# First sequence's input tiles transposed on TensorE, V tiles on two bank pairs, and a reordered VectorE queue in an eight-core transformer kernel

## What was changed

For the first sequence the 16 normalised tiles are transposed by TensorE (8 transposes of 128 x 128 into one of the banks 6 and 7, one eviction by ScalarE) instead of by a DMA; the projections then use banks 0 to 5 and run content before rotary, and the loads of weights and biases are issued in another order. For both sequences the last V tiles alternate between the bank pairs 6, 7 and 4, 5, with two of them ahead of the bias matmul. In every attention the mask of a step is put behind the next step's scores, and the reciprocal of the sums is made in four parts; in the first sequence's first attention ScalarE evicts one of the two output banks. The ternary pass yields between its two halves.

```diff
@@ -493,10 +493,14 @@
     k.want = False
 
 
-def emit_late_consts(k):
-
+def emit_biases(k):
     d = k.d
     k.t_const = [k.dma(ap, d[n], k.landing()) for n, ap in k.bias.items()]
+
+
+def emit_late_consts(k):
+
+    d = k.d
     k.t_const.append(k.dma(k.nb, d["l1f_nb"], k.landing()))
     k.t_i16 = k.dma(k.i16[0:16, :], d["c_ident"][0:16, 0:16], k.landing())
     k.t_ec = k.dma(k.ec, d["c_ec"], k.landing(), q=k.gp)
@@ -593,7 +597,8 @@
     return k.memset(k.gp, v, 1.0, after)
 
 
-def emit_attention(k, tag, causal, bias_of, bias_tok, q_tok, k_tok, v_tok, finish, rate):
+def emit_attention(k, tag, causal, bias_of, bias_tok, q_tok, k_tok, v_tok, finish, rate,
+                   act_copy=False):
 
     pt = [v3(k.bf(PT_KB + 2 * i, 1024), 2, 512) for i in range(3)]
     stg = [k.f32(STG_KB + 4 * i, 1024) for i in range(2)]
@@ -635,11 +640,15 @@
                     after=[tok, bias_tok(qb), pt_free[j]])
         s[0].free = [e]
         s[1].free = [e]
+        p_tok[i] = e
+
+    def emit_mask(i):
+
+        qb, c, kt, off, last = steps[i]
         if causal and kt >= 4 * qb:
-            dd = pt[j][:, :, off:off + 128]
+            dd = pt[i % 3][:, :, off:off + 128]
             tri = dims(k.tri, [[0, 2], [1, 128]])
-            e = k.tt(k.dve, dd, dd, tri, ALU.mult, [e, k.t_tri])
-        p_tok[i] = e
+            p_tok[i] = k.tt(k.dve, dd, dd, tri, ALU.mult, [p_tok[i], k.t_tri])
 
     def emit_pv(i):
         qb, c, kt, off, last = steps[i]
@@ -656,7 +665,11 @@
             return
         par = state["npair"] % 2
         state["npair"] += 1
-        w0 = k.copy(k.dve, stg[par][:, 0:512], k.ps(k.ob[0].idx), [tok, stg_free[par]])
+        if act_copy:
+            w0 = k.activ(stg[par][:, 0:512], k.ps(k.ob[0].idx), AF.Identity,
+                         after=[tok, stg_free[par]])
+        else:
+            w0 = k.copy(k.dve, stg[par][:, 0:512], k.ps(k.ob[0].idx), [tok, stg_free[par]])
         w1 = k.copy(k.dve, stg[par][:, 512:1024], k.ps(k.ob[1].idx), [tok, stg_free[par]])
         k.ob[0].free = [w0]
         k.ob[1].free = [w1]
@@ -672,7 +685,7 @@
         state["sum_toks"] += [s0, s1]
         state["evac"] += [a, b]
         if c == 7:
-            state["late"] = [3, qb, state["sum_toks"], state["evac"]]
+            state["late"] = [3, qb, state["sum_toks"], state["evac"], 0]
             state["sum_toks"] = []
             state["evac"] = []
 
@@ -687,31 +700,39 @@
 
     def emit_recip():
 
-        n, qb, toks, evac = state["late"]
+        n, qb, toks, evac, part = state["late"]
         if n > 0:
             state["late"][0] -= 1
             return
-        state["late"] = None
-        while k.zone["rec_used"]:
-            k.idle()
-        k.zone["rec_used"] = True
-        rec = k.rec[0:16, :]
+        if part == 0:
+            while k.zone["rec_used"]:
+                k.idle()
+            k.zone["rec_used"] = True
+
+        cols = slice(part * 128, (part + 1) * 128)
 
         def frec(e):
             with k.nc.allow_low_precision(reason="recip"):
-                return e.reciprocal(rec, sums)
+                return e.reciprocal(k.rec[0:16, cols], sums[:, cols])
         r = k.dve.put(frec, [toks, k.zone["rec"]])
+        if part < 3:
+            state["late"][4] += 1
+            return
+        state["late"] = None
         k.zone["sum"] = [r]
         k.side.add(finish(qb, r, evac))
 
     for i in range(len(steps)):
         emit_s(i)
+        if i >= 1:
+            emit_mask(i - 1)
         if i >= 2:
             emit_pv(i - 2)
         if state["late"]:
             emit_recip()
         rs, rb = rate(steps[i][0], i)
         k.tick(0.55 + 0.55 * (512 - steps[i][3]) / 512, rs, rb)
+    emit_mask(len(steps) - 1)
     emit_pv(len(steps) - 2)
     emit_pv(len(steps) - 1)
     while state["late"]:
@@ -800,10 +821,14 @@
         st["w"][name] = (v, tok)
     st["wload"] = wload
     at = A_KB[seq]
+    if seq == 0:
+
+        k.identb = k.bf(113, 128)
+        k.t_identb = k.dma(k.identb, d["c_ident"], k.landing(), q=k.gp)
+        wload("l0_wq", at["wq"], 8, 256)
+        yield
+        wload("l0_wkv", at["wkv"], 8, 256)
     wload("l0_wqr", at["wqr"], 8, 256)
-    yield
-    if seq == 0:
-        st["wstart"] = [st["x3"]]
     st["cosb"] = k.bf(at["cos"], S)
     st["sinb"] = k.bf(at["sin"], S)
     st["cos"] = k.dma(st["cosb"], d["c_cos"], land(k, "cos"), st["wstart"],
@@ -811,10 +836,11 @@
     st["sin"] = k.dma(st["sinb"], d["c_sin"], land(k, "sin"), st["wstart"],
                       q=k.gp)
     wload("l0_wkr", at["wkr"], 8, 256)
-    wload("l0_wq", at["wq"], 8, 256)
-    wload("l0_wkv", at["wkv"], 8, 256)
     if seq == 0:
         emit_late_consts(k)
+    else:
+        wload("l0_wq", at["wq"], 8, 256)
+        wload("l0_wkv", at["wkv"], 8, 256)
     wload("l0_wqc", at["wqc"], 2, 896)
 
 
@@ -840,7 +866,6 @@
         x_tok[t] = k.dma(xs[i], x[tile_rows(t), :], xl[i], xfree[i])
     for t in range(4):
         load(t)
-    st["x3"] = x_tok[3]
     live = []
 
     def tile(t):
@@ -856,8 +881,21 @@
         if t + 4 < NT:
             load(t + 4)
         yield
-        w = k.dmat(k.XT[:, :, tile_rows(t)], xb[i], bl[i], [a, start])
-        bfree[i] = [w]
+        if seq == 0:
+
+            yield from k.pause(1.5)
+            b = k.bank[6 + t % 2]
+            for dc in range(8):
+                ds = slice(dc * 128, (dc + 1) * 128)
+                tok = k.tr(k.psbf(b.idx)[:, ds], xb[i][:, ds], k.identb,
+                           [a, k.t_identb, b.free] if dc == 0 else (), dc == 7)
+            w = k.activ(k.XT[:, :, tile_rows(t)], v3(k.psbf(b.idx), 8, 128), AF.Identity,
+                        after=[tok])
+            b.free = [w]
+            bfree[i] = [tok]
+        else:
+            w = k.dmat(k.XT[:, :, tile_rows(t)], xb[i], bl[i], [a, start])
+            bfree[i] = [w]
         st["xin"][t] = w
         live.remove(t)
 
@@ -879,7 +917,8 @@
         k.side.add(head)
         first = emit_a_weights(k, 0)
         next(first)
-        while k.astate["xin"][2] is None:
+        emit_biases(k)
+        while k.astate["xin"][3] is None:
             k.idle()
         next(first, None)
     st_ = k.astate
@@ -894,7 +933,7 @@
     k.xpool = []
     cq = v3(k.bf(129, 2 * S), 2, S)
     ckv = v3(k.bf(137, 2 * S), 2, S)
-    state = {"n": 0, "ring": list(k.bank)}
+    state = {"n": 0, "ring": k.bank[0:6] if seq == 0 else list(k.bank)}
 
     def group(lhs, rhs, nk, after):
         b = state["ring"][state["n"] % len(state["ring"])]
@@ -906,11 +945,7 @@
         return b, tok
     tq = {}
     rope_free = [[], []]
-    for nq in range(NQB):
-        while any(xin[t] is None for t in range(4 * nq, 4 * nq + 4)):
-            k.idle()
-        cs = slice(nq * 512, (nq + 1) * 512)
-        xts = [xin[t] for t in range(4 * nq, 4 * nq + 4)]
+    def rotary(nq, cs, xts):
         for name, bname, dst in (("l0_wqr", "l0_bqr", k.Q), ("l0_wkr", "l0_bkr", k.K)):
             wv_, wt = w[name]
             bs = []
@@ -932,7 +967,10 @@
             a = k.activ(dst[:, 7, cs], t1, AF.Gelu, after=[a3, start])
             rope_free[i] = [a]
             tq[(bname, nq)] = a
-            tr_done = a3
+            state["tr"] = a3
+        return tok
+
+    def content(nq, cs, xts):
         for name, bname, dst in (("l0_wq", "l0_bq", cq), ("l0_wkv", "l0_bkv", ckv)):
             wv_, wt = w[name]
             for oc in range(2):
@@ -943,7 +981,15 @@
                             after=[tok, k.t_const, start])
                 b.free = [a]
                 tq[(bname, nq)] = a
-                pe_stage1 = tok
+        return tok
+    for nq in range(NQB):
+        while any(xin[t] is None for t in range(4 * nq, 4 * nq + 4)):
+            k.idle()
+        cs = slice(nq * 512, (nq + 1) * 512)
+        xts = [xin[t] for t in range(4 * nq, 4 * nq + 4)]
+        for part in ((content, rotary) if seq == 0 else (rotary, content)):
+            pe_stage1 = part(nq, cs, xts)
+        tr_done = state["tr"]
         if seq == 0 and nq == 1:
             k.bg.add(emit_quant_all(k))
     k.drain()
@@ -958,11 +1004,12 @@
                                         [tq[("l0_bqr", nq)] for nq in range(4)]])
     wvv, wvt = w["l0_wv"]
     vtoks = []
+    vslots = [(k.bank[6], k.bank[7])]
 
     def v_tile():
         t = len(vtoks)
-        s = (k.bank[6], k.bank[7])
-        ps = k.ps(6, 2)
+        s = vslots[t % len(vslots)]
+        ps = k.ps(s[0].idx, 2)
         for half in range(2):
             hs = slice(half * 512, (half + 1) * 512)
             for kc in range(2):
@@ -1031,13 +1078,16 @@
     m2 = k.ts(k.dve, nmax[0], nmax[0], k2, None, ALU.mult, after=[m1])
     m3 = k.tt(k.dve, v3(pr16, 4, 16), dims(nmax[0], [[1, 4], [0, 16]]),
               dims(k.i16[0:16, :], [[0, 4], [1, 16]]), ALU.mult, [m2, k.t_i16])
+
+    vslots.append((k.bank[4], k.bank[5]))
+    while len(vtoks) < NT - 3:
+        v_tile()
     tok = k.mm(k.ps(0)[:, 0:64], k.ones[0:16, :], pr16, True, True,
```

(9 more changed lines are left out.)

## What the kernel has to compute

```python
x = x + _layernorm(_L0_attn_ref(_layernorm(x), ...))   # block A, causal
x = x + _layernorm(_L0_ffn_ref(_layernorm(x), ...))    # block B, ternary weights
x = x + _layernorm(_L1_attn_ref(_layernorm(x), ...))   # block C
x = x + _layernorm(_L1_ffn_ref(_layernorm(x), ...))    # block D

def _L0_attn_ref(x, ...):                  # S=2048, E=1024, H=16, HD=64
    cq = _gelu(x @ wq + bq);    q_c = cq @ wqc + bqc;   q_r = x @ wqr + bqr
    ckv = _gelu(x @ wkv + bkv); k_c = ckv @ wkc + bkc;  k_r = x @ wkr + bkr
    v = (ckv @ wv + bv)
    q_r = _apply_rope(q_r, cos, sin);   k_r = _apply_rope(k_r, cos, sin)
    q = _gelu(concatenate([q_c, q_r]));  k = _gelu(concatenate([k_c, k_r]))
    scores = jnp.where(causal, -inf, q @ k.T / 8)
    return softmax(scores) @ v @ wo + bo
```

## Where the time went without the edit

| | |
|---|---|
| time, median of 3 runs | 5199.13 us (5186.46 to 5839.49) |
| profiled execution: time / span of its slowest core | 5190.64 us / 5188.8 us |
| PE (TensorE matmul) busy | 4666.3 us, 90% |
| DVE (VectorE) busy | 2223.3 us, 43% |
| ACT (ScalarE) busy | 2424.9 us, 47% |
| POOL (GpSimd) busy | 1110.9 us, 21% |
| idle of PE before L190 matmuls | 504.5 us |
| chain that ended last | PE 75%, DVE 11%, DMA 5%, ACT 4% |

### One profiled run, no edit

One profiled execution on the slowest core, in us unless ns is written; L12 is line 12 of the kernel. 1 busy time (PEld: TensorE's weight loads), 2 busy tenths in 40 slices (PEclk: granted clock), 3 DMA queues, 4 the chain that ended last, 5 costly groups with the idle time before them and its releaser, 6 DMA issues.

```text
span 5188.8 us, 56602 instructions; the slowest of 8 cores (5160.5 to 5188.8 us)
## 1 busy us (share of the span) xinstructions
PE 4666.3 (90%) x20932; PEld 1793.4 (35%) x20932; DVE 2223.3 (43%) x3647; ACT 2424.9 (47%) x2779; POOL 1110.9 (21%) x1127
## 2 busy tenths in 40 slices
PE   5788787999999998999998898999999998899999
PEld 2222233444422222444443222444442222244444
DVE  4787754454113343311464554555411334331135
ACT  2466651232398886111224787233239888611121
POOL 1037742233111100012110101334310110001210
PEclk9678898999999999999999899999999999999999
DMA  8646545334223321200260212533320112130002
GB/s 182 168 161 195 188 163 154 111 117 112 50 47 81 63 84 57 87 25 1 61 183 16 68 56 78 173 106 125 103 50 11 54 41 80 49 96 25 1 33 90
DMA packets 318183, 459.50 MB, mean 89 GB/s; under 512 B 194014, under 2 KB 216352, under 8 KB 308192
## 3 DMA queue, kind: packets, MB, share of 16 engines
q1 hardware_dynamic: 290160, 414.62, 25.8%
q0 software_dynamic: 27760, 41.26, 5.1%
HBM read 368.46 MB, written 98.70 MB: 90 GB/s over the span
## 4 chain that ended last, share of the span: by engine, by line
PE 75%; DVE 11%; DMA 5%; ACT 4%; issue 3%; POOL 2%; SPq 1%; DVEq 0%; ACTq 0%; POOLq 0%
PE pall L190 75%; ACT arena L201 4%; DVE arena L217 3%; DVE arena L214 2%; DVE arena L204 2%; DMA arena<-l0f_wfcT 1%; DMA arena<-arena 1%; POOL arena L208 1%; DVE cols L536 1%; DVE cols L537 1%; DVE cols L221 1%; DMA arena<-x_in 1%; DMA arena<-l0f_w2T 1%; SPq L233 1%; DMA arena<-wfc_scr 1%
## 5 line engine op out<-in xcount | busy, mean ns | idle before, releaser
L190 PE MATMUL pall<-arena 128*128 128x512 bf16 (+6 forms) x20908 | 4662.7, 385 | 504.5 <-DVE arena L204 105.4
L190 PEld LDWEIGHTS pall<-arena 128*128 128x128 bf16 (+4 forms) x20908 | 1789.2, 100 | 3371.6 <-issue 1884.6
L201 ACT ACTIVATE arena<-pall,cols 128x1024 bf16<-128x1024 f32 (+1 forms) x2032 | 1926.2, 1022 | 1084.9 <-PE pall L190 1062.7
L201 ACT ACTIVATE arena<-pall 128x512 bf16<-128x512 f32 (+1 forms) x432 | 278.3, 644 | 1305.3 <-PE pall L190 1305.0
L204 DVE TENSOR_TENSOR arena<-arena 128x512 f32<-128x512 f32 (+4 forms) x740 | 519.2, 706 | 651.3 <-ACT arena L201 591.5
L204 POOL TENSOR_TENSOR arena<-arena 128x512 f32<-128x512 f32 (+1 forms) x472 | 549.5, 1164 | 1031.7 <-ACT arena L201 624.8
L204 POOL TENSOR_TENSOR cols<-cols 128x1 f32<-128x1 f32 (+2 forms) x282 | 190.3, 675 | 1855.8 <-DVE cols L208 1551.7
L217 DVE CAST arena<-pall 128x512 bf16<-128x512 f32 (+1 forms) x160 | 119.1, 744 | 668.1 <-PE pall L190 667.9
L217 DVE COPY arena<-pall 128x512 f32<-128x512 f32 (+1 forms) x258 | 165.2, 682 | 428.5 <-PE pall L190 427.1
L217 POOL CAST arena<-arena 64x512 bf16<-64x512 f32 (+1 forms) x136 | 84.0, 618 | 907.6 <-DVE arena L217 846.0
L208 POOL TENSOR_SCALAR arena<-arena,cols 128x512 bf16<-128x512 f32 x128 | 227.6, 1789 | 45.5 <-DMA arena<-l0f_wfcT 21.8
(11 more groups left out here) (55 smaller groups left out, 588.1 us busy)
## 6 DMA issues: line engine op xcount, KB each, us to landing
arena<-wfc_scr SPq DMA_DIRECT2D x64, 1024.0 KB, 5.4
z_scr<-arena SPq DMA_DIRECT2D x96, 512.0 KB, 2.6
arena<-z_scr SPq DMA_DIRECT2D x96, 512.0 KB, 4.0
arena<-x_in SPq DMA_DIRECT2D x64, 512.0 KB, 5.7
arena<-l0f_wfcT SPq DMA_DIRECT2D x64, 512.0 KB, 5.2
arena<-l0f_w2T SPq DMA_DIRECT2D x64, 512.0 KB, 4.3
arena<-w_scr SPq DMA_DIRECT2D x8, 2048.0 KB, 15.1
arena<-wqf_scr SPq DMA_DIRECT2D x64, 256.0 KB, 2.6
```

What stands on the lines that cost most here:

```text
L190: return self.pe.put(lambda e: e.matmul(out, lhsT, rhs, start=start, stop=stop), after, signal)
L201: lambda e: e.activation(out, in_, func, bias=bias, scale=scale), after)
```

## A guess before measuring

The prediction took TensorE to bound most of the span, but not where the change acts. Its terms, 15 + 8 + 25 + 7 = 55 us off 5199, gave 5144 us, range 5105 to 5182.

## On the chip

The kernel now needs 1.6% less time.

The kernel with the change takes 0.9843 of the time of before (95% interval 0.9809 to 0.9876), from 5196.9 us to about 5115 us, 82 us less (64 to 99). The profiled execution took 5107.88 us, with a span of 5106.3 us on its slowest core. The median span of the eight cores fell from 5178.65 to 5099.95 us.

The account below looks back on a forecast made before the run.

Parts of the forecast that it names:

- 15 us for the head: Kernel start: first projection 30 us earlier, less about 12 us for transposes with evictions and about 3 us of waits.
- 8 us for the V tiles: Last five V tiles: two bank pairs hide VectorE's part, 5 x 1.2 us, plus 2 us covering the bias-maximum wait.
- 25 us for the first causal attention: First attention: later masks, ScalarE copies, quartered reciprocal and split quantisation step take 25 us of TensorE's 84 us of waits.
- 7 us for the second sequence: Second sequence's attention: causal masks delay it too, without quantisation beside it; a quarter of the first attention's gain, 7 us.
- the DMA engines would stay the limit: Head: at 182 GB/s already moved, four x tiles with two weights should be there after some 20 us.
- the way to the slower side: Quantisation in VectorE's queue swallows the earlier start, and 32 copies on ScalarE delay the exponentials by 15 to 20 us: 5215 us.

## Review

### Why the prediction was right in direction and range, and where its steps failed

The prediction was 5144 us, 55 us less than before; measured were about 5115 us, 82 us less (64 to 99), inside its range of 5105 to 5182 us. Its four terms were 15 us for the head, 8 us for the V tiles, 25 us for the first causal attention and 7 us for the second sequence. Three main causes make the measured gain, each shown by a kernel that has only that part. Over repeated executions the median of the eight cores' spans fell by 19.7 us with the new head (input tiles transposed by TensorE, loads in another order), by 19.9 us with the V tiles on two bank pairs, and by 39.0 us with the reordered queues of the attention, of which the reciprocal in four parts alone took 20 us. That is 78.6 us in sum, and 78.7 us in the profile of the kernel with all. By the slowest core the three kernels gained 16 us (8 to 23), nothing that shows (the interval goes from 26 us longer to 23 us shorter) and 31 us (16 to 46), in the same order.

That the total fell into the range is in part luck: the term for the first causal attention was 25 us and 9.5 us were measured, while gains left out of the sum, 11.6 us at the second sequence's V tiles and 15 us in the blocks behind the attentions, more than made up for it.

- **The first projection would start at 28 us instead of 58.78 us, and 15 us of the 30 would stay.** The start was right: 27.56 us on the slowest core. The cost was too high in one term and too low in another. The transposes were put at 12 us with their evictions; the first 48 of the 128 ran before the first projection, and the other 80 took 5.6 us of TensorE. The waits for weights were put at 3 us and were 12.5 us (4.18 us for wkv, 8.29 us for wkr). With the head alone 23.0 us are left at the start of the first attention. That the order of the loads alone does not give this is shown: with the new order but the transposing DMAs kept, the kernel was at 0.9996 (0.9982 to 1.0010) of before, and its first attention started 8.1 us earlier. TensorE's transposes with the old order were not run. That the DMA engines would stay the limit is not shown either: from 20 to 40 us they moved 151 GB/s, where they had moved 182.

- **The earlier start would be swallowed by the quantisation in VectorE's queue, as the way to the slower side.** It was not: with the head alone the lead was 23.0 us at the first attention, 22.4 us at its end and 21.5 us at the end of the kernel.

- **Five V tiles would save 1.2 us each, and 2 us more, 8 us.** This step was sized at under half of what it measured. There are six tiles, three of them ahead of the bias matmul, the V tiles of the second sequence are changed too and were left out of the sum, and the prediction took the 1.88 us of four matmuls as a fixed length. It was a length at half the clock: in the second sequence the 34 matmuls of the stretch were busy for 13.69 us at a granted clock of 0.55 and afterwards for 7.63 us at 1.00. With this part alone the stage became 11.5 us shorter in the first sequence and 11.6 us in the second, and the kernel some 20 us, not 8.

- **The first attention would lose 25 of the 84 us for which TensorE waited for VectorE.** This step failed as a mechanism. The idle time of TensorE stayed, 98.1 us before and 98.2 us after. On the slowest cores its waits for VectorE's evictions (L217) fell by 24.7 us and those for VectorE's combined operations (L214) by 14.3 us, and they came back as waits for ScalarE, to which half of the output copies had been moved (20.6 us more), and for VectorE's masks and additions (L204, 15.1 us more). The stage still became 9.5 us shorter, since the busy time of the same work fell by 10.4 us with the granted clock at 0.86 after 0.84. The yield between the halves of the ternary step is its largest piece: alone it made this attention 7.9 us shorter. ScalarE's eviction alone gave 3.9 us and the late mask 1.3 us, neither of them clear of the spread, and the reciprocal nothing. The four together made it 15.2 us shorter without the head and the V tiles; why only 9.5 us are left beside these is not shown. The V tiles alone made this attention 3.8 us longer and the head alone 1.4 us, without a change of its code; that is the spread meant here.

- **The second sequence would gain a quarter of that, 7 us.** The causal attention gained 5.1 us there, but the sum stopped at its end. The reciprocal of the sums is in every attention, and cut into four it took, by itself, some 11 us off the second causal attention and 4 and 8 us off the later blocks of the two sequences (C and D). With all of the change these three stages are 5.1, 3.7 and 7.6 us shorter. The late mask stands in the way of more in the second causal attention: with mask and reciprocal it took 360.2 us in the median of the cores, with the reciprocal alone 356.1 us. A reciprocal of 3.34 us was never priced, since the prediction looked at it only as one of four pieces inside the first attention's waits.

The Trainium skill says on the page "TensorE: Matmul & The Clock Gate", section "Part 4: PE-mode transpose", that a 128 x 128 bf16 transpose took about 275 ns in one kernel, that its result must be copied out of PSUM, and that the full clock does not engage for it. By the 275 ns the 128 transposes would be 35 us, an estimate. On the time this trace does not agree, and decides: sixteen took 2.03 us at the start (127 ns each) and 1.06 us between projections (66 ns each). On the clock it shows only that transposes do not take the full level away: the stretch from 64 to 80 us, 48 transposes among 55 matmuls, was granted a clock of 1.00. Whether transposes alone would bring it, no run here shows. The copy out of PSUM is there, 1.03 us of ScalarE for a tile.

What stays open: whether the rise of the granted clock in the attentions comes from the length of single gaps or from their spacing. No run here changed only the gaps.

### What to carry to other kernels

Before a row's duration is put in a sum, look at the granted clock of its stretch: four matmuls that take 1.86 us between waits of 1.41 us may take 1.02 us once the waits are gone, so that closing the gaps pays about twice. A removed wait on one engine's queue is no gain by itself while the total idle time of the limiting engine stays; here 39 us of waits went and 36 us came back with other owners. Two changes that each shorten a stage need not add up there: the late mask took back some 4 us of what the divided reciprocal had given. List every place that a changed helper runs in, both sequences and every attention, before the terms are added.

### What the runs showed of the hardware

- TensorE transposes of 128 x 128 bf16 took 66 ns each, sixteen in 1.06 us, between projection matmuls, and did not lower the granted clock (1.00 from 64 to 80 us).
- In the kernel before three issues of transposing DMAs held the sync queue for 18.09 us (timeline of that queue, slowest core), while most issues of small loads behind them took some 0.5 us each (0.43 to 1.35). The time of one issue varied widely: with the DMAs kept and the loads in the new order the first three took 7.29 us.

```profile
15.92 18.09 SPq L229 DMA_TRANSPOSE arena<-arena  x3
34.06 0.58 SPq L233 DMA_DIRECT2D cols<-l_bq  x1
```

- The granted clock was at its full level ahead of a wait of 3.15 us and at its lower level behind it, and while 1.86 us of matmuls and 1.41 us of idle time alternated it stayed there, 0.50 from 2837 to 2857 us, although TensorE was busy for 12.66 of these 20 us.
- A VectorE reciprocal on only 16 partitions took 3.34 us for 512 columns and 0.88 us for 128: 6.4 ns for each further column, (3341 - 882) / 384, where a copy of 512 columns on all 128 partitions took 0.68 us.
